# A graph layer's first part: written-out orders for the engines, one ring of staging and one of PSUM banks, and per-row work moved between engines

**Profiler page.** The page is one execution under the profiler, slowest core; times in us unless marked ns, Lnnn a source line. Parts: engine busy times, 40 slices in busy tenths (PEclk is TensorE's granted clock), DMA queues, the critical chain, the costliest instruction groups (busy, mean ns, idle before and its releaser), DMA issues.

```text
span 425.0 us, 7069 instructions
## 1 busy us (share of the span) xinstructions
PE 402.6 (95%) x2678; PEld 217.5 (51%) x2678; DVE 178.6 (42%) x553; ACT 132.6 (31%) x293; POOL 137.4 (32%) x183
## 2 busy tenths in 40 slices
PE   3888999988999999999999999999999999999996
PEld 2766666543544444444444444444444444444465
DVE  1599999974104700462026400650047004800002
ACT  2467888864510311131111311041104110411121
POOL 0245788774401531045104510451035201521120
PEclk9999999999999999999999999999999999999999
DMA  7997756402750014001400121011301140010001
GB/s 243 338 312 217 206 178 158 125 19 67 183 149 2 25 51 123 2 25 50 124 1 26 49 82 41 4 48 47 99 0 30 46 123 2 25 49 26 25 26 49
DMA packets 56457, 36.07 MB, mean 85 GB/s; under 512 B 1648, under 2 KB 54384, under 8 KB 56432
## 3 DMA queue, kind: packets, MB, share of 16 engines
q1 hardware_dynamic: 56432, 35.72, 29.1%
HBM read 27.33 MB, written 8.39 MB: 84 GB/s over the span
## 4 chain that ended last, share of the span: by engine, by line
PE 53%; DVE 30%; POOL 7%; issue 5%; ACT 2%; DMA 1%; SPq 1%; POOLq 0%; DVEq 0%; ACTq 0%
PE acc L745 15%; PE acc L747 15%; PE acc L746 15%; DVE stage L530 7%; DVE stats L518 4%; POOL rstd L380 4%; DVE mat L446 4%; DVE norm L464 3%; DVE stage L422 3%; PE acc L845 2%; DVE stage L510 2%; DVE mv L523 2%; PE tp L752 2%; DMA stage<-in_adj_dram 1%; PE tp L753 1%
## 5 line engine op out<-in xcount | busy, mean ns | idle before, releaser
L745 PE MATMUL acc<-mat,g 128*128 128x512 f16 x496 | 188.0, 379 | 1.6 <-DVE g L470 1.6
L747 PE MATMUL acc<-mat,g 128*128 128x512 f16 x496 | 188.0, 379 | 0.0
L746 PE MATMUL acc<-mat,g 128*128 128x512 f16 x496 | 188.0, 379 | 0.0
L510 DVE SCALAR_TENSOR_TENSOR stage<-stage,acc 128x512 f16<-128x512 f16 x31 | 21.2, 686 | 189.7 <-ACT stage L646 189.7
L747 PEld LDWEIGHTS acc<-mat,g 128*128 128x128 f16 x496 | 48.5, 98 | 58.5
L745 PEld LDWEIGHTS acc<-mat,g 128*128 128x128 f16 x496 | 48.6, 98 | 54.1 <-issue 2.5
L746 PEld LDWEIGHTS acc<-mat,g 128*128 128x128 f16 x496 | 48.5, 98 | 51.3
L372 POOL TENSOR_TENSOR stage<-stage 128x512 f32<-128x512 f32 x31 | 44.9, 1450 | 86.6 <-ACT stage L655 86.6
L655 ACT ACTIVATE stage<-tp,y_out 128x128 f32<-128x128 f32 x124 | 35.2, 369 | 88.6 <-PE tp L754 84.7
L646 ACT ACTIVATE stage<-acc 128x512 f16<-128x512 f32 x31 | 18.6, 601 | 85.5 <-PE acc L747 84.4
L530 DVE TENSOR_SCALAR stage<-stage,mv,gain 128x128 f32<-128x128 f32 x96 | 30.7, 395 | 22.6 <-POOL gain L382 22.6
(11 more groups left out here) (69 smaller groups left out, 358.6 us busy)
## 6 DMA issues: line engine op xcount, KB each, us to landing
stage<-in_x_dram SPq DMA_DIRECT2D x16, 512.0 KB, 5.1
out_dram<-stage SPq DMA_DIRECT2D x31, 256.0 KB, 2.3
stage<-in_adj_dram SPq DMA_DIRECT2D x9, 256.0 KB, 5.0
xln<-in_x_dram SPq DMA_DIRECT2D x16, 128.0 KB, 3.9
stage<-in_adj_dram SPq DMA_DIRECT2D x2, 896.0 KB, 8.1
stage<-in_adj_dram SPq DMA_DIRECT2D x2, 832.0 KB, 8.8
stage<-in_adj_dram SPq DMA_DIRECT2D x2, 768.0 KB, 8.5
stage<-in_adj_dram SPq DMA_DIRECT2D x2, 704.0 KB, 5.8
```

The lines of the kernel that those rows point to most:

```text
L510: nc.vector.scalar_tensor_tensor(out=u16[:, j % 2, 1], in0=u16[:, j % 2, 0], scalar=U_DOWN, in1=acc[:, j, :], op0=ALU.mult, op1=ALU.subtra ...
L745: nc.tensor.matmul(acc[:, j, :], g[:, par, m, 0, :], mat[:, m, 0, cols], start=(m == 0), stop=False)
L746: nc.tensor.matmul(acc[:, j, :], g[:, par, m, 1, :], mat[:, m, 0, cols], start=False, stop=False)
L747: return nc.tensor.matmul(acc[:, j, :], g[:, par, m, 2, :], mat[:, m, 1, cols], start=False, stop=(m == NB - 1))
```

**Starting point.**

| what | value |
|---|---|
| time, median of 3 runs | 426.74 us (426.66 to 426.87) |
| the profiled execution's own span | 425.0 us |
| PE busy | 402.6 us, 95% |
| DVE busy | 178.6 us, 42% |
| ACT busy | 132.6 us, 31% |
| POOL busy | 137.4 us, 32% |
| first transposes of shell 0 start | 10.89 us |
| first sum on DVE of the chain that ended last | 17.37 us |
| last block row of batch 0's products starts | 103.67 us |

**Reference program.**

```python
def reference(x, adj, L0_gnn_W):              # x (8, 2048, 128), adj (2048, 2048), W (128, 128), float32
    h = jnp.maximum(_layernorm(x, axis=-1), 0.0)
    HW = jnp.einsum('bnf,fo->bno', h, W)
    A_norm = jax.nn.relu((A + A.T) * 0.5)     # A is adj
    D = jnp.sum(A_norm, axis=1)
    d_inv_sqrt = jnp.where(D > 0, D_safe ** (-0.5), 0.0)
    DAD = d_inv_sqrt[:, None] * A_norm * d_inv_sqrt[None, :]
    L_norm = jnp.eye(N) - DAD
    out = jnp.einsum('nm,bmo->bno', L_norm, HW)
    return x + jax.nn.relu(out)
```

**Change tried.** Shells go through a ring of 55 blocks for rows and one of 32 for columns; together these hold as much as the slots before. The first four shells are loaded in pieces of four blocks. One ring of four PSUM banks serves T, C and M. Each engine has a written-out order of the first part. The two normalisations of a block row go from DVE to ACT (scale and shift, with the relu). The degree, the positive degree, the gain and a new shift are made on DVE, of which the first three were on POOL; the power stays on POOL. The copy of the diagonal block is gone, the negated part of `g` goes from ACT to POOL, and the high halves of shells 1 to 3 go from POOL to ACT. The mirror stores copy 32-bit words in place of 16-bit ones. The warm-up matmuls are 88 in place of 94, in six groups.

```diff
-    ROWS, COLS, XLN, DIAG = 4, 2, 4, 3
+    ROWS, COLS, XLN, DIAG = 55, 32, 4, 3
+    PIECED, BANKS, ACT_HI = 4, 4, 4
...
+    row_at, row_after = ring([NB - k for k in range(NB)], ROWS)
+    col_at, col_after = ring([NB - 1 - k for k in range(NB)], COLS)
+    STAGE = (ROWS + COLS) * P
...
-        tp = psum("tp", [P, 2, CW], F32)
-        ft = psum("ft", [P, 2, BPC, 2, P], F16)
+        tp = psum("tp", [P, BANKS, CW], F32)
...
+        mat_words = mat.bitcast(U32)
+        tp_words = tp.bitcast(U32)
+        tp_halves = tp.bitcast(F16)
...
-        PRODUCTS = [0, 0, 4, 4, 4, 4, 4, 3, 4, 3, 4, 3, 4, 3, 4, 3, 4, 5, 4]
...
+        PE_ORDER = (
+            "T0.0 W12 T0.1 W12 T0.2 W12 T0.3 W10 T1.0 W14 T1.1 W28 M0.0 T1.2 T1.3 M0.1 T2.0 C0 P0.0 "
+            "T2.1 P0.1 T2.2 T2.3 P0.2 M0.2 T3.0 M0.3 P0.3 T3.1 C1 M1.0 M1.1 M1.2 T3.2 T3.3 P1.0 M1.3 "
+            "P1.1 C2 P1.2 M2.0 M2.1 T4.0 T4.1 M2.2 T4.2 P1.3 P2.0 M2.3 P2.1 T5.0 T5.1 C3 T5.2 M3.0 P2.2 "
+            "M3.1 P2.3 M3.2 T6.0 T6.1 C4 P3.0 M4.0 M4.1 P3.1 P3.2 T6.2 P3.3 T7.0 M4.2 T7.1 C5 P4.0 T7.2 "
+            "P4.1 M5.0 M5.1 P4.2 T8.0 T8.1 P4.3 M5.2 C6 P5.0 T9.0 P5.1 P5.2 T9.1 C7 P5.3 M6.0 M6.1 M6.2 "
+            "T10.0 P6.0 M7.0 P6.1 T10.1 M7.1 C8 P6.2 C9 M8.0 T11.0 P6.3 T11.1 M8.1 P7.0 M9.0 P7.1 P7.2 "
+            "T12.0 P7.3 P8.0 T13.0 M9.1 P8.1 P8.2 P8.3 T14.0 C10 M10.0 P9.0 P9.1 P9.2 M10.1 C11 C12 "
+            "P9.3 P10.0 T15.0 C13 P10.1 M11.0 P10.2 M12.0 M13.0 P10.3 P11.0 P11.1 C14 P11.2 P11.3 P12.0 "
+            "P12.1 P12.2 P12.3 P13.0 P13.1 M14.0 P13.2 P13.3 P14.0 P14.1 P14.2 P14.3 P15.0 P15.1 P15.2 "
+            "P15.3 "
+        ).split()
+        steps = [(u[0], *(int(n) for n in u[1:].split("."))) for u in PE_ORDER]
...
+        def bank_free(pe, *use):
+            n = use_of[use] - BANKS
+            if n >= 0:
+                kind, k, *i = uses[n]
                 if kind == "T":
...
+                    pe.wait_ge(sum_done, t_before[k] + i[0] + 1)
+                elif kind == "M":
+                    pe.wait_ge(matT_stored, f_before[k] + i[0] + 1)
...
+            def load_pieces(k):
+                for i, (j, n) in enumerate(blocks_of(k)):
+                    if i == 0:
+                        row_free(k)
+                        col_free(k)
+                    load_row(k, j, n, piece_here[k][i])
+                    if j == k:
+                        load_col(k, k + 1, n - 1, piece_here[k][i])
+                    else:
+                        load_col(k, j, n, piece_here[k][i])
+                    if i == 1:
+                        load_xln(k)
+            for k in range(PIECED):
+                load_pieces(k)
+            for k in range(PIECED, NB):
                 load_shell(k)
...
-            def copy_diag(k):
+            pool.wait_ge(consts_done, 5)
+            def hi_half(k):
                 pool.wait_ge(relu_done, k + 1)
...
-            def factors(k):
...
+                nc.gpsimd.tensor_scalar(mat[:, k, 0, (k + 1) * P:N], row_part(k, k + 1, NB - 1 - k),
+                                        -1.0 / LO_UP, 1.0, ALU.mult, ALU.mult).then_inc(hi_pool_done, 1)
+            def variances(k):
+                pool.wait_ge(mv2_done, k + 1)
+                nc.gpsimd.tensor_scalar(pre3[:, k, 0:2], mv2[:, k, :, 1], LN_EPS, None, ALU.add
+                                        ).then_inc(veps2_done, 1)
+            def roots(k):
+                pool.wait_ge(veps2_done, k + 1)
+                pool.wait_ge(pre_done, k + 1)
                 nc.gpsimd.tensor_tensor(inv3[:, k, :], pre3[:, k, :], minus_half[:, 0:3], ALU.pow
                                         ).then_inc(inv3_done, 1)
...
+            def g_neg2(k):
+                pool.wait_ge(ghi2_done, k + 1)
+                nc.gpsimd.tensor_scalar(g[:, :, k, 2, :], g[:, :, k, 0, :], -1.0 / LO_UP, 1.0, ALU.mult, ALU.mult
+                                        ).then_inc(gneg2_done, 1)
+            variances(0)
+            roots(0)
+            variances(1)
+            g_neg2(0)
...
+            def degree(k):
+                dve.wait_ge(relu_done, k + 1)
+                if k >= 1:
+                    dve.wait_ge(colacc_done, k)
+                nc.vector.tensor_tensor(deg[:, k:k + 1], rowacc[:, k:k + 1], colacc[:, k:k + 1], ALU.add
+                                        ).then_inc(deg_done, 1)
+            def positive(k):
+                dve.wait_ge(deg_done, k + 1)
+                nc.vector.scalar_tensor_tensor(out=pre3[:, k, 2:3], in0=deg[:, k:k + 1], scalar=0.0,
+                                               in1=deg[:, k:k + 1], op0=ALU.is_le, op1=ALU.add
+                                               ).then_inc(pre_done, 1)
+            def gains2(k):
+                if k == 0:
+                    dve.wait_ge(consts_done, 5)
+                dve.wait_ge(inv3_done, k + 1)
+                nc.vector.scalar_tensor_tensor(out=gain2[:, k, :], in0=inv3[:, k, 0:2], scalar=inv3[:, k, 2:3],
+                                               in1=g_up[:, :], op0=ALU.mult, op1=ALU.mult).then_inc(gain2_done, 1)
+            def shifts2(k):
+                dve.wait_ge(gain2_done, k + 1)
+                nc.vector.scalar_tensor_tensor(out=shift2[:, k, :], in0=mv2[:, k, :, 0], scalar=-1.0,
+                                               in1=gain2[:, k, :], op0=ALU.mult, op1=ALU.mult
+                                               ).then_inc(shift2_done, 1)
...
+            def lo_half(k, first, last):
+                if k >= ACT_HI:
+                    dve.wait_ge(hi_pool_done, k + 1 - ACT_HI)
+                else:
+                    dve.wait_ge(hi_act_done, k + 2 if last == NB else 1)
+                cols = slice(first * P, last * P)
+                i = nc.vector.scalar_tensor_tensor(
+                    out=mat[:, k, 1, cols], in0=mat[:, k, 0, cols], scalar=LO_UP,
+                    in1=row_part(k, first, last - first), op0=ALU.mult, op1=ALU.add)
+                if last == NB:
+                    i.then_inc(lo_done, 1)
...
-            def normalize2(k):
...
-                for b in range(2):
-                    nc.vector.tensor_scalar(norm2[:, b, :], xln[:, k % XLN, b, :], mv2[:, k, b, 0:1],
-                                            gain2[:, k, b:b + 1], ALU.subtract, ALU.mult).then_inc(norm2_done, 1)
...
+            sums(0, 0)
+            statistics2(0)
+            sums(0, 1)
+            sums(0, 2)
+            sums(0, 3)
+            aggregate2(0)
+            sums(1, 0)
+            degree(0)
+            positive(0)
+            diagonal(0)
+            lo_half(0, 1, HALF)
+            gains2(0)
+            lo_half(0, HALF, NB)
+            shifts2(0)
+            diagonal_lo(0)
+            sums(1, 1)
+            sums(1, 2)
+            sums(1, 3)
+            statistics2(1)
+            aggregate2(1)
+            g_lo2(0)
+            sums(2, 0)
+            add_colsums(0)
...
+                nc.scalar.copy(mat_words[:, j:j + n, :, k * P // 2:(k + 1) * P // 2],
+                               tp_words[:, bank_of("M", k, i), 0:n * P].rearrange("p (n h w) -> p n h w", n=n, h=2)
+                               ).then_inc(matT_stored, 1)
...
+            def norm_2(k):
+                act.wait_ge(shift2_done, k + 1)
+                if k >= 2:
+                    act.wait_ge(glo2_done, k - 1)
+                for b in range(2):
+                    nc.scalar.activation(norm2[:, k % 2, b, :], xln[:, k % XLN, b, :], ACT.Relu,
+                                         scale=gain2[:, k, b:b + 1], bias=shift2[:, k, b:b + 1]
+                                         ).then_inc(norm2_done, 1)
             def g_hi2(k):
                 act.wait_ge(norm2_done, 2 * k + 2)
-                nc.scalar.activation(g[:, :, k, 0, :], norm2[:, :, :], ACT.Relu).then_inc(ghi2_done, 1)
...
-                nc.scalar.activation(g[:, :, k, 2, :], g[:, :, k, 0, :], ACT.Copy, scale=-1.0 / LO_UP
-                                     ).then_inc(gneg2_done, 1)
...
+                nc.scalar.activation(g[:, :, k, 0, :], norm2[:, k % 2], ACT.Copy).then_inc(ghi2_done, 1)
...
+            def hi_half(k, first, last):
+                act.wait_ge(relu_done, k + 1)
+                nc.scalar.activation(mat[:, k, 0, first * P:last * P], row_part(k, first, last - first), ACT.Copy,
+                                     scale=-1.0 / LO_UP).then_inc(hi_act_done, 1)
+            relu(0, 0, 3, rowacc)
+            relu(0, 3, NCH, colacc)
+            hi_half(0, 1, HALF)
+            hi_half(0, HALF, NB)
+            diagonal_hi(0)
+            norm_2(0)
+            g_hi2(0)
+            mirror(0, 0)
+            mirror(0, 1)
...
```

More of the change, by code:

```diff
@@ L9 @@
 F16 = mybir.dt.float16
+U32 = mybir.dt.uint32
 P = 128
@@ L45, in gnn_kernel, with ring @@
     assert F == P and B % 2 == 0 and NB % BPC == 0
[L48 to L55, removed]
+    def ring(blocks, capacity):
+        first, last, at = [], [], 0
+        for k, n in enumerate(blocks):
+            if at + n > capacity:
```

(349 more changed lines are left out.)

363 lines of the change are left out of this document (136 added, 227 removed).

**Predicted.** VectorE limits the first part before, TensorE next: 76.5 us of work from about 22 us, plus 1.5 us of waits, ends it at 100, 6.3 us earlier; 426.7 - 6.3 = 420.4, rounded to 420.0 us, 415.5 to 424.5 in 8 of 10 cases.

**Outcome.** Run time went down by 1.6%.

The changed kernel takes 420.38 us (median of 4 executions, 418.02 to 421.22) against 426.80 us before (426.66 to 426.87, 4 executions). The ratio is 0.9835, with a 95% interval of 0.9806 to 0.9865. The profiled execution took 420.39 us. The fourth, with a mean clock of 1.00, took 418.02 us.

A forecast was written before the change was run, and what follows sets the result against it.

The forecast's parts named there:

- The gain lies in the first part: Second part's seven TensorE batches left alone; the first part ends 6.3 us earlier, near 100 instead of 106.3 us.
- The main cause: First part, VectorE the limit: 32 normalisations, 19.1 us, leave it and 64 small steps come; some 10 us lighter.
- products kept back: Slow tail of the first part: products kept back cover each last block row's wait for GpSimd's small steps; no size given.
- VectorE "some 10 us lighter": First part: VectorE loses 19.1 us of normalisations and gains 64 small steps at 151 ns, 9.7 us or somewhat less.
- The end of the first part by TensorE's work: 76.5 us of TensorE work, most not before about 22 us, ends at 98.5; perhaps 1.5 us of waits make 100.
- The strongest way to the other side: First part: engines wait behind one shared bank ring, 0.55 us at each of 16 shells, 8.8 us; about 429 us; slower 0.09.

**Why the prediction was right.**

**The gain lies in the first part: right.** The prediction let the second part stand and moved the end of the first by 6.3 us. The first matmul with W came 6.37 us earlier, and the rest took 318.9 us in both traces.

**The main cause: right, with a second half that was underrated.** The prediction put the gain on taking 19.1 us of normalisations off VectorE, and said of GpSimd's chain only that products kept back would cover it. The normalisations moved alone in the old kernel gave 4.7 us (422.36 against 427.03 us). Put back alone in the changed kernel they left a gain of 4.6 us out of 6.4 (422.43 us). The short steps (degree, positive degree and gain) put back on GpSimd alone left 4.0 (423.0 us). Both put back gave 427.52 against 427.13 us: the whole gain was gone. So the measured 6.4 us come from two shortenings together: VectorE's load, and the chain of short steps through GpSimd that leads to each row of `g` and each diagonal block. That products kept back cover this chain is the half that was wrong: with both put back they are still kept back, and TensorE waits 5.2 us between 70 and 106 us, mostly for `g` and the diagonal blocks.

**What each of the two is worth: open, because TensorE's clock moved too.** Undone one at a time they cost 1.8 and 2.4 us, undone together 6.8, as if each hid the other. But the changed kernel's median contains a fall of the clock that most executions with one part undone don't have. Times in us, median and number of executions, the kernel before as it was timed beside the last one:

| kernel | all | mean clock 0.998 or more |
|---|---|---|
| before | 427.13 (13) | 427.06 (10) |
| changed | 420.38 (4) | 418.02 (1) |
| changed, the two waits for loads filled with matmuls | 419.56 (4) | 419.56 (4) |
| normalisations put back | 422.43 (4) | 422.33 (3) |
| short steps put back | 423.0 (7) | 422.48 (5) |
| both put back | 427.52 (10) | 426.65 (5) |

Against 418.02 us the two cost 4.3 and 4.5 us one at a time and 8.6 together, a plain sum; but that is a single execution. Against the kernel with filled waits, which does extra matmuls, they cost 2.8, 2.9 and 7.1. So how much one hides the other isn't shown. One link between them is: with the gain on GpSimd the normalisation starts together with GpSimd's high half, and with both put back the 32 cost VectorE 13.1 us, against 9.8 with the normalisations alone put back. All these kernels also keep the written orders of the changed one, so a part of what a step costs when put back may be that the orders don't fit it.

**The written orders, rings, 32-bit stores and late products: no gain by themselves.** With both put back, all of these are there, and the time is that of the old kernel. They bring the matrix forward (last low half at 93.64 against 95.42 us) and the products back, and the products then wait. What they are worth once load and chain are short no run shows: both moves in the old kernel, with its old orders, were not tried. Between the normalisation alone (422.36 us) and the whole change lie 2.0 us, or 4.3 against the execution at full clock, and the short steps are in that too. With 16-bit stores, 12.7 us more on ScalarE, the time was 420.85 us, all four executions at a clock of 0.998 or more; that is 0.5 us above the changed kernel's median and 2.8 above its execution at full clock, so what the 32-bit stores give is open as well.

**A term that was sized wrongly: VectorE "some 10 us lighter".** The prediction took 151 ns for each of the 64 small steps, 9.7 us. They took 155 to 304 ns, 13.6 us in all; from 9 to 100 us VectorE was busy 79.9 us before and 74.1 after, 5.8 us less. The other side of that sum also was not what it seemed: of the 19.1 us, some 9 were waiting behind GpSimd's high half, since the same 32 instructions took 9.8 us in the changed kernel with them put back, where no high half ran beside them.

**The end of the first part by TensorE's work: right in sum, by luck, since two errors cancel.** The prediction counted 76.5 us of work from 22 us on and 1.5 us of waits, 100 us in all; the last product starts at 99.02 us and the first matmul with W at 99.69. But at 20.99 us, when the first products start, TensorE already has 35 T blocks, 16 M blocks and 30 column sums behind it, by the prediction's own prices 5.6 us. And the losses were some 7 us, not 1.5: 4.7 us of waits for loads and VectorE, 0.7 us at issue, and 1.7 us by 3.4 us of half clock. The prediction left out the loads and the clock. The DMA engines are full from 30 to 42 us (share 1.00, before 0.81), and TensorE waits 3.5 us for them between 20 and 48 us; the fall of the clock follows. These waits came with the new orders and rings and not with a lighter VectorE: the kernel with both steps put back has 3.2 us of them between 20 and 50 us, the old kernel with the normalisation alone moved has none. For VectorE there was one wait of 1.24 us, before the column sums at 68.95 us. The fall also explains how near 420.4 us came to the measured median: at full clock the one execution took 418.02 us.

**The strongest way to the other side did not come.** It had each engine waiting behind the shared ring of banks, 0.55 us a shell, which a late mirror store holds up. From 20 us to its last product TensorE's waits in the changed kernel are for loads (3.5 us), for VectorE (1.2 us) and at issue (0.7 us), none for a bank that a late mirror store held. The mechanism exists all the same: with the slower 16-bit stores TensorE waited 2.8 us for such banks, a third of the 8.8 us feared.

**What to carry to other kernels.**

Before crediting a large change to one of its parts, do that part alone, undo it alone, and undo it together with the other suspects: here one part gave 4.7 of 6.4 us alone and cost only 1.8 undone, and only undoing two together took the whole gain away. Before reading such differences, compare executions with the same granted clock: here the clock moved a kernel's time by 1 to 4 us, as much as the parts in question, and set beside 418.02 us the 1.8 becomes 4.3. Delaying GpSimd's high half to free VectorE made the kernel slower, by 14.9 and 3.7 us, because GpSimd was itself busy some 8 of 10 us; taking work off VectorE helped. When the busy sum of a group has a mean well above its median (641 against 343 ns), look at what runs beside the long ones before counting it as work.

**What the runs showed of the hardware.**

A VectorE instruction with one SBUF input that takes 0.34 us took up to 1.76 us beside a GpSimd instruction, ending within 0.1 us of it. It goes the other way too: in the kernel before, GpSimd's copy of a diagonal block takes 0.30 us alone and 1.81 us beside a VectorE instruction with two SBUF inputs (42.76 us, beside one from 42.67 of 1.75 us).

TensorE's clock fell to 1.2 GHz for 3.4 us after waits of 1.1 and 1.9 us with 4 us of nearly unbroken work between them, in the profiled execution of the changed kernel. Three of its four executions had a mean granted clock of 0.994 to 0.995 and took 420.38 to 421.22 us; the fourth, at 1.00, took 418.02 us. With both waits filled with matmuls all four executions had 0.998 to 1.00.

ScalarE copied the same bytes from PSUM as words of 32 bits (at most 512 a partition) in 17.6 us for the 36 stores, and as words of 16 bits (at most 1024) in 30.3.
